# Weighing the first class of a section pair one unit later in an attention and expert block

### What does this kernel compute?

```python
def attention(x, w):                      # w: inter_palace_weight
    q = x.reshape(B, T, 16, 8).transpose(0, 2, 1, 3)
    scores = einsum('bhqd,bhkd->bhqk', q, q) * 8 ** -0.5
    m = where(arange(T)[:, None] % 8 == arange(T)[None, :] % 8, 1.0, sigmoid(w))
    return einsum('bhqk,bhkd->bhqd', softmax(scores * m), q)

h = layernorm(x) * (1 + ca) + sa
x = x + ga * attention(h, w)
h = layernorm(x) * (1 + cb) + sb
top_p, top_i = top_k(softmax(h @ router_W + router_b), 3)
x = x + gb * (shared_expert(h) + sum over top_i of top_p * expert(h))
```

### What was edited?

The first class of each pair but the very first (`opens_pair`) is no longer weighed behind the scores of its own unit but behind the scores of the next one, ahead of any class that is weighed there. The turns of the normalised rows of the first two stages (`h2T`, the second number of a `ROUTE` entry) stand at units 51 and 95 in place of 50 and 94.

```diff
-ROUTE = ((47, 50, 54, 59, 62), (91, 94, 98, 103, 106), (143, 146, 150, 155, 158))
+ROUTE = ((47, 51, 54, 59, 62), (91, 95, 98, 103, 106), (143, 146, 150, 155, 158))
...
+def opens_pair(cl):
+    return cl > 0 and cl % (2 * C) == 0
...
                 scores(u)
+                for cl in WEIGH.get(u - 1, []):
+                    if opens_pair(cl):
+                        weigh(cl)
                 for cl in WEIGH.get(u, []):
-                    weigh(cl)
+                    if not opens_pair(cl):
+                        weigh(cl)
                 for use in SIDE.get(u, []):
                     side(use)
```

### Where does the old version spend its time?

One profiled execution on the slowest core, in us unless ns is written; L12 is line 12 of the kernel. 1 busy time (PEld: TensorE's weight loads), 2 busy tenths in 40 slices (PEclk: granted clock), 3 DMA queues, 4 the chain that ended last, 5 costly groups with the idle time before them and its releaser, 6 DMA issues.

```text
span 352.4 us, 6964 instructions
## 1 busy us (share of the span) xinstructions
PE 324.4 (92%) x2542; PEld 158.8 (45%) x2542; DVE 163.4 (46%) x583; ACT 285.3 (81%) x276; POOL 83.9 (24%) x106
## 2 busy tenths in 40 slices
PE   3788989999899999989999999999999999999992
PEld 1642222222333333423333322233247898998992
DVE  7895014333252443250647040135106785775884
ACT  2778999999999999899999999999994776442440
POOL 5793000530100000010003676400000102777100
PEclk9999999999999999999999999999999999998998
DMA  7688999624000199940000111145733632123001
GB/s 210 226 322 279 316 329 317 199 88 183 2 1 2 39 304 390 385 171 0 2 1 18 47 45 47 47 121 143 262 91 103 202 141 104 53 55 108 19 32 35
DMA packets 36267, 47.90 MB, mean 136 GB/s; under 512 B 3683, under 2 KB 20358, under 8 KB 36230
## 3 DMA queue, kind: packets, MB, share of 16 engines
q1 hardware_dynamic: 34258, 43.86, 37.3%
q0 software_dynamic: 1536, 3.16, 3.2%
q10 hardware_dynamic: 436, 0.39, 0.4%
HBM read 26.92 MB, written 22.45 MB: 140 GB/s over the span
## 4 chain that ended last, share of the span: by engine, by line
PE 64%; DVE 13%; ACT 7%; issue 6%; DMA 5%; SPq 2%; POOL 1%; DVEq 0%; ACTq 0%
PE acc L1575 23%; PE slot L1471 14%; ACT prob L783 6%; PE slot L1662 5%; PE acc L1662 3%; PE spare L1424 3%; DMA KK<-kw 2%; PE slot L1639 2%; PE slot L1638 2%; PE slot L1640 2%; PE slot L1623 2%; DVE oT L1051 2%; PE slot L1613 1%; PE spare L1529 1%; POOL rstd L633 1%
## 5 line engine op out<-in xcount | busy, mean ns | idle before, releaser
L783 ACT ACTIVATE prob<-slot 128x1536 f32<-128x1536 f32 x171 | 236.4, 1479 | 10.5 <-PE slot L1471 9.7
L1575 PE MATMUL acc<-prob,val 128*18 128x512 f32 x1024 | 135.4, 601 | 2.4 <-DVE oT L1051 2.3
L1471 PEld LDWEIGHTS slot<-QQ,KK 32*128 32x128 f32 x768 | 43.7, 186 | 125.7 <-ACT prob L783 82.8
L1471 PE MATMUL slot<-QQ,KK 32*128 32x512 f32 (+1 forms) x768 | 92.5, 408 | 7.4 <-ACT prob L783 4.9
L633 POOL TENSOR_TENSOR rstd<-rstd,power 128x4 f32<-128x4 f32 (+1 forms) x6 | 7.5, 1242 | 161.7 <-DVE rstd L890 161.7
L801 ACT ACTIVATE prob<-slot,bcol 128x512 f32<-128x512 f32 x31 | 21.0, 689 | 28.1 <-PE slot L1640 28.1
L1575 PEld LDWEIGHTS acc<-prob,val 128*18 128x18 f32 x1024 | 17.5, 96 | 30.8 <-issue 27.6
L1313 DVE SCALAR_TENSOR_TENSOR att<-slot,cwd,att 128x128 f32<-128x128 f32 x80 | 22.5, 344 | 7.5 <-PE slot L1662 7.2
L711 POOL DMA_INDIRECT xs_d<-xtok,line x24 | 23.5, 980 | 7.5 <-issue 6.4
L721 POOL DMA_INDIRECT QQ<-ys_d,line x16 | 16.0, 1003 | 26.9 <-DMA ys_d<-prob 22.3
L1662 PEld LDWEIGHTS slot<-w2g,prob 128*128 128x128 f32 x160 | 21.6, 198 | 1.7
(11 more groups left out here) (264 smaller groups left out, 320.2 us busy)
## 6 DMA issues: line engine op xcount, KB each, us to landing
KK<-wcat SPq DMA_DIRECT2D x32, 128.0 KB, 2.1
KK<-kd SPq DMA_DIRECT2D x14, 256.0 KB, 5.2
QQ<-qd SPq DMA_DIRECT2D x14, 256.0 KB, 5.4
KK<-kw SPq DMA_DIRECT2D x14, 256.0 KB, 5.8
xs_d<-ffT SPq DMA_DIRECT2D x1, 2580.0 KB, 11.6
rows<-xs_d SPq DMA_DIRECT2D x10, 258.0 KB, 4.0
ys_d<-prob SPq DMA_DIRECT2D x10, 256.0 KB, 2.0
rows<-in_L_ffn_eW SPq DMA_DIRECT2D x2, 960.0 KB, 8.6
```

The costliest lines, as they stand in the source:

```text
L783: nc.scalar.activation(ring[:, at:at + n * CH], slot[u % 2][:, 0:n * CH], ACT.Exp, scale=SCALE).then_inc(exp_done, 1)
L1471: return mm(dst, KK[n][r, s, c * M:(c + 1) * M], QQ[n][r, lo:hi], start=True, stop=True, tile_position=(32 * q, 0))
L1575: last = mm(acc[32 * q:32 * q + 2 * HV], val[:, b, n // 2, c, q, HV * odd:HV * odd + 2 * HV], prob[:, (G * cl + q) % RING], start=c == 0 a ...
```

### What were the times without the change?

| | |
|---|---|
| time, median of 3 (lowest to highest) | 352.17 us (351.4 to 353.23) |
| profiled execution: its time, its span | 354.14 us, 352.4 us |
| mean granted TensorE clock in it | 0.991 |
| busy: TensorE matmuls | 324.4 us, 92% of the span |
| busy: ScalarE | 285.3 us, 81% |
| busy: VectorE | 163.4 us, 46% |
| busy: GpSimd | 83.9 us, 24% |

### What was predicted before the run?

ScalarE's exponentials were taken to set the pace in the attention units, so only its gaps counted. Terms -1.4 - 0.4 + 1.4 + 0.5 gave about +0.1 us: predicted 352.3 us, range 350.4 to 354.3.

### What happened to the run time?

The kernel now needs 0.68% less time.

The changed kernel takes 349.96 us (median of 17 runs, 349.51 to 351.16) against 352.38 us for the kernel before, timed beside it. The ratio is 0.9932 with a 95% interval of 0.9915 to 0.9949: 0.7% faster, where no change was forecast and the range began at 350.4. Each of the 171 units has one exponential on ScalarE; they are numbered here from 0, and "the stretch" is the time from the start of exponential 21 to the start of exponential 170, the last.

What follows compares the result with a forecast made beforehand.

Steps and rivals of the forecast that it cites:

- two turns of normalised rows, one unit later: Units 50 and 94: TensorE stands 1.05 us before rows are normalised; one unit later the turn fits between scores, -1.4 us.
- Its way to slower: Turns in units that also weigh hold next scores up as long as before; with new gaps 354.2 us; slower overall 0.21.
- The new wait on the ring: Seven pairs: gap about 0.35 us each; replaces 0.59 and 0.53 at two (-0.4), one unchanged, four new (+1.4 us).
- a ring wait that is hidden: Alternative at the pairs: exponentials do not visibly wait for ring places; time near 350.3 us; faster overall 0.17.
- the charge for two classes in one unit: Five pairs where the next class is weighed in the same unit: scores behind it about 0.1 us late each, +0.5 us.
- The premise that ScalarE sets the pace: Attention units: 30 exponentials follow without a gap in 40.89 us, pitch 1.36 us; TensorE works one unit ahead.

### Why was the prediction wrong?

The measured time is 349.96 us against 352.38 us. The forecast was no change, at +0.1 us, and its sum had four terms. Each of the 171 units of the attention has one exponential on ScalarE, numbered here from 0; keys come in 8 classes, two rounds of them form a pair, and the first class of each pair but the very first, here called the opening, is the one that is now weighed a unit later. What the starts of the exponentials in the traces of the two kernels show of each term, from exponential 21 to 170:

| term | forecast | measured |
|---|---|---|
| two turns of normalised rows, one unit later | -1.4 us | -1.69 us |
| seven pairs, exponential that waits for the opening class | -0.4 + 1.4 = +1.0 us | +1.02 us |
| exponentials behind those, where two classes are weighed in one unit | +0.5 us | -0.90 us for the three behind each opening |
| all others | 0 | -0.17 us |
| sum | +0.1 us | -1.75 us (213.17 to 211.42) |

- **The main cause is the turns.** TensorE stood 1.05 and 1.20 us at them until VectorE had normalised the rows, with the next scores behind it, and ScalarE, which waited for those scores, lost 0.83 and 0.86 us. One unit later the rows are ready when TensorE arrives. With the turns moved alone, the exponentials behind their old places, 51 and 95, came 1.35 and 1.33 us after the ones before in place of 2.17 and 2.19, and the kernel took 350.83 us, ratio 0.9948 (0.9923 to 0.9973). This step of the prediction was right in mechanism and 0.3 us too small. Its way to slower, that the turn in the fuller unit holds the next scores up as long as before, did not come about; its price for that, 354.2 us, does not follow from its terms either, which without the turns come to +1.5 us, or 353.7 us.
- **Why it was too small:** the forecast took the idle time that the timeline gives ahead of an entry, 0.72 and 0.71 us. In this trace an exponential lasts 1.45 us and the next begins 1.35 us after its start; the records of neighbours overlap by 0.1 us when nothing waits, so an idle time of 0.72 us is a loss of 0.82. The Trainium skill, Perfetto Trace Analysis, section "DVE / Act Engine Instruction", gives a reason: the reported window of such an instruction ends when the memory has acknowledged its writes, while the next may start reading once the engine has finished executing. The overlap seen here agrees.
- **The new wait on the ring came as forecast, its sum in part by luck.** The exponential that overwrites the delayed class in the ring of exponentials waits for it, at all seven pairs: 1.71 to 2.02 us after the one before, where the kernel before had 1.33 to 2.04. That is +0.33 to +0.49 us at four pairs (1.70 in all, forecast 1.4) and -0.33, -0.15 and -0.20 us at the three where the copy of the sums had held the scores up (forecast -0.4 for two of them, nothing for the third). Two errors of 0.3 us cancel in the sum. The prediction also named 350.3 us for a ring wait that is hidden; the measured time lies near it for another reason, as the wait is there.
- **The step that failed is the charge for two classes in one unit.** It was said that the scores behind the two classes come 0.1 us late at five pairs, +0.5 us. Instead those five exponentials came 0.6 us sooner together than in the kernel before, and with the next two behind each of the seven openings it is 0.90 us. No working is given for the 0.1 us; adding up the busy times of the two classes, 1.05 us each, would give 0.1 to 0.2 us. Their records overlap: in the trace of the changed kernel the two take 1.84 us from their first start to the next scores (56.21 to 58.05), so those scores are there before ScalarE is free, and the exponential is not late. With the weighing moved alone, the exponential behind the one that waits came 1.35 us after it at all seven pairs.
- **The same step missed a gain.** In the kernel before, ScalarE was late by about 0.1 us at the first, and at some pairs the second, exponential behind an opening (1.45 to 1.48 us instead of 1.35): TensorE, late from the copy of the sums, takes 1.48 us for a unit with scores and a class (91.56 to 93.04 in the trace of the changed kernel), more than ScalarE's 1.35, so it does not catch up there; that this is the reason is read from the traces and was not tried by itself. No entry of the merged timeline shows such lags; they were read as an undisturbed pitch. They are gone with the change, 0.9 us in all. So the weighing, moved alone, cost 1.04 us in the waits and gave about as much back (213.06 us from exponential 21 to 170 against 213.17): neutral, where the terms of the forecast for it came to +1.5 us. Its runs without a stretch of low clock took 351.98 us in the median against 351.95: it adds nothing that can be seen to the time, and takes nothing off. (The median of all 12 of its runs was 353.57 us, as 8 of them met such a stretch, on which more below.)
- **The premise that ScalarE sets the pace while the attention units run holds only in part.** In the kernel before, 75 of the 149 exponentials from 22 to 170 began within 0.06 us of the end of the records of their scores, so TensorE set the pace there (exponentials 52 to 56 behind the first turn, for one, came 1.41 to 1.47 us apart); in the changed kernel 60 did. In the chain of work that ended last, scores and weighing on TensorE make 37% of that kernel's span (14 and 23), the exponentials 6%.
- **The rest of the 2.4 us is not in the attention units.** 1.75 us of it are. Behind them both kernels run the same instructions, yet the profiled executions differ by 1.96 us there. The kernel before in another execution took 86.76 us for that part instead of 88.48, and the records show why: in the longer one the granted clock of TensorE fell to its half, 1.2 GHz, for 3.4 us, at the end of the expert job that alternates products of 16 and of 128 rows, while TensorE was recorded as busy throughout. Two of six profiles have such a stretch, both there; in the other four the clock stays full behind the same job, so whether the job brings the fall on is not shown. Among runs without so low a mean clock (0.9935 or more), the changed kernel is 1.7 us faster than the kernel before (350.51 against 352.21 us, 4 and 5 runs), which the attention units account for. How often a run meets such a stretch varied (20 of 53 runs of the kernel before, 3 of 24 of the changed one, 4 of 12 with the turns alone, 8 of 12 with the weighing alone); whether the change shifts these odds is open, and with it how much of the 0.7 us left over belongs to the change. The Trainium skill, TensorE: Matmul & The Clock Gate, section "What's actually happening", lists two states of the clock, 1.2 and 2.4 GHz. The clock records of all six profiles have only half and full clock.

### What carries over to other kernels?

Price a wait of the pacing engine by the distance between the starts of its instructions, against the undisturbed distance (here 1.35 us), and never by the idle time or the busy time alone: idle times hid 0.1 us per wait, and two busy times of 1.05 us were 1.84 us of work. The same distances tell which engine sets the pace in which stretch; an average pitch (1.36 us over 30 exponentials) does not. Work that waits for a slow producer on an in-order engine belongs where the producer is surely done, even in a fuller unit: a 0.6 us turn fitted there without loss, while its early place cost 0.8 us. Moving a consumer of a ring later trades a wait on one side for a wait on the other, so look, before moving it, which later instruction needs the place that it frees.

### What did the runs show of the hardware that was not expected?

With TensorE recorded as busy for 2.00 of every 2.00 us, its granted clock still fell to half for about 3.4 us in some executions, and not in others of the same program. In the kernel before it took 1.72 us between two profiles and was most of the spread between runs (351.95 us in the median with a mean clock of 0.9935 or more, 353.73 us below that, 18 and 11 runs); in the changed kernel the medians differ by 0.8 us (350.51 and 351.32 us, 4 and 3 runs).
